# Which of two engines makes the key one-hots in a graph segment sum: 5 or 7 of 21 on ScalarE

**Profiler page.** One profiled execution on the slowest core, in us unless ns is written; L12 is line 12 of the kernel. 1 busy time (PEld: TensorE's weight loads), 2 busy tenths in 40 slices (PEclk: granted clock), 3 DMA queues, 4 the chain that ended last, 5 costly groups with the idle time before them and its releaser, 6 DMA issues.

```text
span 2266.8 us, 102339 instructions
## 1 busy us (share of the span) xinstructions
PE 1983.5 (88%) x38569; PEld 1752.4 (77%) x38570; DVE 1987.5 (88%) x6186; ACT 1578.5 (70%) x2973; POOL 1703.4 (75%) x1387
## 2 busy tenths in 40 slices
PE   1679889998998999899989998998999899899984
PEld 1568778887887888788778787877888788788874
DVE  3969889898989898899889898988998899889984
ACT  1657677776767786677667776767776677677754
POOL 4878787887878787878777787878787878888700
PEclk7889999999999999999999999999999999999997
DMA  7233333333333333343333334343433333333202
GB/s 141 55 72 72 76 70 81 78 72 76 76 84 70 84 72 84 64 92 73 75 74 81 75 72 85 73 84 65 87 78 84 65 83 77 76 75 72 48 3 57
DMA packets 475430, 169.01 MB, mean 75 GB/s; under 512 B 441312, under 2 KB 453112, under 8 KB 474712
## 3 DMA queue, kind: packets, MB, share of 16 engines
q1 hardware_dynamic: 426794, 111.49, 23.0%
q0 software_dynamic: 44896, 47.21, 10.6%
q10 hardware_dynamic: 3218, 3.20, 0.7%
HBM read 158.58 MB, written 3.20 MB: 71 GB/s over the span
## 4 chain that ended last, share of the span: by engine, by line
DVE 39%; PE 29%; issue 16%; POOL 5%; DVEq 4%; ACT 4%; DMA 2%; ACTq 0%; SPq 0%; POOLq 0%
DVE hot_lo L861 19%; PE count_ps L1476 12%; PE x_ps L1489 12%; DVE hot_key L860 11%; POOL rows L539 5%; PE unit_ps L1401 4%; DMA dst_row<-dst,row_i 2%; ACT compared L1254 1%; DVEq L764 1%; DVE sums L777 1%; ACT counts L1279 1%; DMA counts<-dst 1%; DVEq L858 1%; DVE sums L767 1%; DVEq L755 1%
## 5 line engine op out<-in xcount | busy, mean ns | idle before, releaser
L539 POOL DMA_INDIRECT rows<-x,g_src_cols x1280 | 1605.7, 1254 | 406.5 <-issue 383.1
L1279 ACT ACTIVATE counts<-count_ps 128x588 f32<-128x588 f32 (+1 forms) x1324 | 922.4, 744 | 550.6 <-PE count_ps L1476 547.0
L861 DVE SCALAR_TENSOR_TENSOR hot_lo<-count,cols 128x256 fp32r<-128x256 f16 x2528 | 1165.8, 476 | 0.1
L1476 PE MATMUL count_ps<-hot_key,hot_lo 128*128 128x294 f32 x5056 | 931.3, 321 | 181.5 <-DVE hot_lo L861 80.1
L1476 PEld LDWEIGHTS count_ps<-hot_key,hot_lo 128*128 128x128 f32 x5056 | 727.5, 193 | 280.9 <-issue 110.1
L1489 PE MATMUL x_ps<-counts,x_tab 128*64 128x63 f32 x23716 | 871.2, 226 | 20.1 <-DVE sums L777 20.0
L1489 PEld LDWEIGHTS x_ps<-counts,x_tab 128*64 128x64 f32 x23716 | 788.8, 139 | 87.4 <-issue 33.0
L860 DVE TENSOR_SCALAR hot_key<-count,cols 128x294 fp32r<-128x294 f16 x1926 | 722.6, 375 | 73.5 <-PE count_ps L1476 72.1
L1236 ACT ACTIVATE hot_key<-far_key,all_ones 128x294 fp32r<-128x294 f16 x602 | 326.1, 542 | 19.6
L1234 ACT ACTIVATE far_key<-count,neg_key 128x294 f16<-128x294 f16 x602 | 316.2, 525 | 0.1
L1401 PE MATMUL unit_ps<-rows,g_hot 128*32 128x64 f32 x5120 | 105.6, 243 | 0.0
(11 more groups left out here) (199 smaller groups left out, 800.7 us busy)
## 6 DMA issues: line engine op xcount, KB each, us to landing
rows<-edge_attr SPq DMA_DIRECT2D x196, 512.0 KB
rows<-x,g_src_cols POOLq DMA_INDIRECT x1280
out<-x_tab SPq DMA_DIRECT2D x12, 256.0 KB
counts<-dst SPq DMA_DIRECT2D x1, 928.0 KB
a_stage<-dst SPq DMA_DIRECT2D x19, 48.0 KB
a_stage_w<-edge_weight SPq DMA_DIRECT2D x19, 48.0 KB
g_stage<-src SPq DMA_DIRECT2D x20, 32.0 KB
g_stage<-dst SPq DMA_DIRECT2D x20, 32.0 KB
```

The costliest lines, as they stand in the source:

```text
L539: pool.indirect_dma_start(out=g_x[:, i, t, :], out_offset=None, in_=x, in_offset=bass.IndirectOffsetOnAxis(ap=g_src_cols[at.p][:, k:k + 1] ...
L861: dve.scalar_tensor_tensor(hot_lo[h][:, :, :], count16[:, 0:P].unsqueeze(1).to_broadcast([P, 2, P]), cols_[:, LO, j:j + 1], cols_[:, W_LOW ...
L1279: act.activation(to, count_ps[(g + e) % 2][:, 0:n, 0:KEYS].rearrange("p a (h d) -> p a h d", d=D), ACT.Copy).then_inc(counts_read, 1)
L1476: done = pe.matmul(count_ps[(g + e) % 2][:, k % 2, 0:KEYS], hot_lo[h][:, i, :], hot_key[h][:, :], start=(i == 0), stop=(i == 1))
```

**Old kernel.**

- time, median of 3 runs: 2262.38 us (2261.71 to 2264.43)
- profiled execution: 2268.77 us, span 2266.8 us
- TensorE matmul busy: 1983.5 us (88%)
- VectorE busy: 1987.5 us (88%)
- ScalarE busy: 1578.5 us (70%)
- GpSimd busy: 1703.4 us (75%)
- mean granted TensorE clock: 0.949 of full
- `hot_key` on VectorE, L860: 1926 instructions, mean 375 ns
- `hot_lo` on VectorE, L861: 2528 instructions, mean 476 ns
- `hot_key` on ScalarE, L1234 and L1236: 602 of each, mean 525 and 542 ns
- evacuation on ScalarE, L1279: 1324 instructions, mean 744 ns
- count matmuls, L1476; `sum_x` matmuls, L1489: 5056, 931.3 us busy; 23716, 871.2 us busy

**Reference program.**

```python
h = feat_src @ node_w.T                 # x: 12500 x 64
rf = review_feat @ review_w.T           # edge_attr_64: 400000 x 64
m = (h[src_idx] + rf) * edge_w
agg = segment_sum(m, dst_idx, num_segments=12500)
out = layernorm(x + agg, axis=-1)
```

**Change tried.** In a group of 21 spans, ScalarE makes the keys of spans 1, 4, 7, 10, 13, 16 and 19, and VectorE those of the other 14. Before, ScalarE made those of spans 1, 5, 9, 13 and 17. With it moves the evacuation behind which ScalarE makes a key: before, these were evacuations 1, 3, 5, 8 and 10 of a group (counted from 0), now 0, 2, 3, 5, 6, 8 and 9.

```diff
-ACT_KEYS = (1, 5, 9, 13, 17)
+ACT_KEYS = (1, 4, 7, 10, 13, 16, 19)
```

**Outcome.** New time over old: 0.9972, so close to no change.

The changed kernel takes 2258.49 us (median of 14 runs) beside 2264.51 us for the kernel before (14 runs): ratio 0.9972, 95% interval 0.9959 to 0.9984, so 6 us or 0.28% faster. The forecast was 2238 us, 1.1% faster; the time lies in its range, the size is about a quarter of what was forecast. The profiled execution took 2262.81 us, span 2260.8 us.

A forecast was written before the change was run, and what follows sets the result against it. VectorE and TensorE were taken as both close to full, ScalarE as having room. Of 67 us off VectorE, 40 us reach the end, less 15 us of bank waits: 2262 - 25 = 2237; predicted 2238 us, range 2205 to 2278.

The forecast's parts named there:

- VectorE's work per key: On VectorE, a key occupies 0.28 us from its start to the next instruction's start; moving 241 keys removes 67 us.
- 60% of it, 40 us, would reach the end: Of VectorE's 67 us, about 60%, 40 us, should shorten the kernel, since in looser stretches VectorE isn't always last.
- waits for ScalarE's count reads would grow by 15 us: TensorE's waits for ScalarE to empty the two count banks, now behind a key after seven of eleven reads, grow about 15 us.
- ScalarE's busy share: In a tight stretch of 100 us, ScalarE rises from 77.5 to about 90 us of a stretch of 97, nearly full.
- The rival: Keys and count reads queue on ScalarE; each group loses 0.8 us instead of winning 0.56; about 2290 us; chance of slower 0.22.

**Why the prediction was right about the direction and wrong about the size.**

**The main cause.** The change came out only 6 us faster (0.28%) because of the place of one key. The new list has span 4 where the old one had span 5, and ScalarE then makes that key (1.0 us) between its read of the last full pair of a group and its short read of the group's last span. TensorE needs the bank of that short read after counting just one pair (0.82 us) and stands for 0.51 us in most groups; the two pairs there take 2.13 us of its time instead of 1.37 us. With span 5 in place of span 4, and the same number of instructions on every engine, the kernel took 2207 us instead of 2258 us, 57 us less than before the change.

**The sum, by runs.** Two keys a group taken from VectorE and given to nobody: -65 us (2264 to 2199). Seven keys on ScalarE, with span 5 and not 4: +8 us (2207). Span 4 instead of 5: +51 us (2258). Together -6 us. In another order of the same kernels: seven keys on ScalarE, with span 5, and VectorE kept busy by two spare comparisons a group: -22 us (2264 to 2242); VectorE relieved of these: -35 us (2207); span 4 instead of 5: +51 us. The price of span 4 is the same in both; the relief is worth 65 or 35 us, depending on what else stands in the kernel.

**VectorE's work per key.** The prediction took 0.28 us from the start of a key to the next start, 241 keys, 67 us. The kernel with that work left out was 65 us faster, so the size fits; but that run doesn't measure the price of a key, as the next point shows.

**That 60% of it, 40 us, would reach the end is neither confirmed nor refuted.** The kernel with that work left out was 65 us faster, 97% of it; but with seven keys on ScalarE, span 5 among them, two spare comparisons a group on VectorE cost 35 us, 52% of it. That 65 comes so near to 67 is luck. The steps of a round of six groups (mean distance from one group's addition into `sums`, L777, to the next, us) show where the time went:

| step of the round | 0 | 1 | 2 | 3 | 4 | 5 |
|---|---|---|---|---|---|---|
| before | 21.14 | 20.52 | 17.24 | 15.75 | 16.63 | 14.44 |
| VectorE's relief alone | 20.83 | 19.31 | 15.91 | 15.71 | 16.35 | 14.36 |
| the change | 22.14 | 19.26 | 15.89 | 16.48 | 16.40 | 15.01 |
| the change with span 5 for 4 | 21.67 | 18.35 | 15.69 | 15.87 | 16.38 | 14.58 |

Steps 1 and 2 give 2.5 of the 3.2 us that a round gains by the relief. The tight steps 3 and 5 gain next to nothing. And steps 1 and 2 gain in every second round only (rounds counted from 0, mean of the two steps together; "loaded as before" means two spare comparisons a group on VectorE):

| steps 1 and 2 together, us | rounds 1, 3, ... 17 | rounds 2, 4, ... 16 |
|---|---|---|
| before | 40.4 | 33.7 |
| VectorE's relief alone | 34.9 | 33.5 |
| the change | 34.5 | 34.8 |
| the change, VectorE loaded as before | 35.1 | 35.2 |
| the change with span 5 for 4 | 33.4 | 33.8 |
| the same, VectorE loaded as before | 35.4 | 34.1 |

In the kernel before, VectorE waits in these odd rounds 3.7 to 5.0 us (once 7.6 us) for a row of destinations that GpSimd gathers, TensorE stops for about 3 us behind it in most of them, and its granted clock is then at the lower level (1.2 GHz) for a while. With the keys left out the wait is 1.0 to 1.5 us, and with the change it is gone. In these steps the nine odd rounds got 49 us shorter by the relief alone, of its 65 us, and 53 us shorter by the change. That isn't the price of VectorE's keys: with seven keys on ScalarE, span 4 among them, and VectorE loaded as before, they got 48 us shorter as well. The prediction had no term for this stop. Why the gathered row comes earlier in each of the other kernels isn't shown.

**That waits for ScalarE's count reads would grow by 15 us was the step that failed.** They grew by 61 us on TensorE (45.8 to 106.6 us), and the runs price the seven keys at 8 + 51 = 59 us. The mechanism was named rightly ("twice in a row after some" of the reads), but it was sized from ScalarE's busy share (forecast 90 us in a stretch of 97, measured 86 to 87 in 100) instead of from the place at which each read is due. The table of steps shows it: the change loses 0.7 us in step 3 and 0.6 us in step 5, which have nothing but the usual work, and 1.0 us in step 0, where the large comparison (1.83 us) now comes behind a key as well. Span 9 for span 10 takes the stop beside that comparison from 1.5 back to 0.5 us, and was worth 7 us.

**The rival, 0.8 us lost a group against 0.56 us won, 2290 us, didn't come about, but was near in kind.** The loss was 59 us in about 120 groups, 0.5 us a group, just under the gain. That the load by itself isn't to blame is shown twice: seven keys with spans 5 and 9 took 2200 us, the time of the relief alone; and five keys with span 4 instead of 5 took 2233 us instead of 2199 us.

**ScalarE's order.** With VectorE loaded again by two spare comparisons a group, the changed kernel took 2258 us as well, while the same comparisons cost 35 us with span 5 in the list: with seven keys on ScalarE and span 4 among them, VectorE's relief brings nothing in total. ScalarE works in its program's order here: the short read began at 1049.14 us, right behind the key's second activation (from 1048.70 us), although its matmuls had ended near 1048.15 us. The Trainium skill, "PSUM — Partial Sum Buffer", section "Engine vs sequencer instructions", says that the queues of ScalarE, VectorE and GpSimd "are strict FIFO"; by that rule the order of issue is all that can place the read ahead of the key, and this trace agrees.

**What to carry to other kernels.**

When work moves to an engine that also empties banks or buffers for the critical engine, don't judge it by that engine's busy share: walk through one period and ask, for each item in its queue, when the critical engine needs it, above all at the seam between periods, where reads can be due closer together than elsewhere. A change that comes out flat can be a large gain and a large loss of the same size; take the relief alone (leave the moved work out) to see the gain, then move one item at a time to find the loss. When leaving work out gives back nearly all of that work's time, look where in the period it came back before you take it for a price per item: here three quarters of it came from one stop in every second round, a wait for a row from a third engine, with a stretch at the lower clock behind it.

**What the runs showed that was not expected.**

The setup ahead of the loop also took part: the first addition into `sums` came at 103.5 us before, 107.0 us after the change and 100.2 us with the relief alone. There the first group is counted with no `sum_x` portion in between. TensorE's waits for ScalarE's reads from 50 us up to this addition are 2.3 us before, 4.4 us after and 2.2 us with the relief alone: that is 2 of the 3.5 us which the change loses here, and none of the 3.3 us which the relief gains.

GpSimd's gathers, whose code wasn't touched, took 1254 ns on the mean before, 1115 ns after, 1180 ns with the relief alone, and 1121 to 1214 ns in the others. That goes with the earlier row of destinations, but which causes which wasn't tested. In the kernels of 2199 and 2200 us they are the largest item of the chain that ended last. The page of the latter:

```profile
POOL 38%; PE 23%; issue 18%; DVE 13%; DMA 3%; ACT 2%; DVEq 2%; ACTq 0%; POOLq 0%; SPq 0%
```

That GpSimd is the next limit is read from this chain and wasn't tested.
